# A graph layer's second product in three fp32r products, and row work of two norms moved to GpSimd

## The edit

The second product takes y and its weight each as a high fp32r part (ScalarE's copy) and a low one (VectorE's difference) and sums three products; the parts lie in buffers that are free in this phase. GpSimd makes the first norm's rows and two of the four tiles of the second norm's; `nmean` is written by ScalarE. The first norm's statistics are taken four units ahead instead of three, and the loads of `x` are issued before those of the attention's weights and of the MLP. In the diff "..." marks what is left out.

```diff
@@ GpSimd @@
+            def first_rows(k):
+                pool.wait_ge(ln_rstd[0], k + 1)
+                if k >= 2:
+                    pool.wait_ge(y_done, UB * (k - 1))
+                for i in range(UT):
+                    ins = pool.tensor_scalar(xn_a[k % 2][:, i, :], x_all[:, UT * k + i, :], centre[:, i:i + 1],
+                                             rstd[:, 0, i:i + 1], ALU.add, ALU.mult)
+                ins.then_inc(ln_rows[0], 1)
+
+            def last_rows(k):
+                pool.wait_ge(ln_rstd[1], k + 1)
+                for i in range(NT, UT):
+                    ins = pool.tensor_scalar(xn_all[:, UT * k + i, :], x_all[:, UT * k + i, :], nmean[:, i:i + 1],
+                                             rstd[:, 1, i:i + 1], ALU.add, ALU.mult)
+                ins.then_inc(ln1_late_rows, 1)
+
             def add_bias(k):
                 pool.wait_ge(ln_rows[0], k + 1)
-                pool.tensor_tensor(unit(x_all, k), unit(x_all, k),
-                                   bias_bc.unsqueeze(1).to_broadcast([P, UT, D]), ALU.add).then_inc(bias_added, 1)
...
+                for b in range(UB):
+                    ins = pool.tensor_tensor(half(x_all, k, b), half(x_all, k, b),
+                                             bias_bc.unsqueeze(1).to_broadcast([P, NT, D]), ALU.add)
+                ins.then_inc(bias_added, 1)
+
+            for k in range(UNITS):
+                first_rows(k)
                 add_bias(k)
+                if k >= 4:
+                    last_rows(k - 4)
+            for k in range(UNITS - 4, UNITS - 1):
+                last_rows(k)
@@ ScalarE @@
             def spread(n, k):
 
+                if n == 1:
+                    act.wait_ge(x1_added, UB * (k + 1))
+                    if after(k, 1):
+                        act.wait_ge(ln1_late_rows, k)
+                    act.activation(nmean[:], sums[:], ACT.Copy, scale=-1.0 / D).then_inc(ln_moments[n], 1)
                 act.wait_ge(ln_moments[n], k + 1)
...
-                for i in range(UT):
+                for i in range(NT if n == 1 else UT):
                     ins = act.activation(xn_all[:, UT * k + i, :], x_all[:, UT * k + i, :], ACT.Identity,
@@ TensorE @@
                     for h in range(NT):
-                        for e in range(DT):
+                        steps = [(e, y, w) for y, w in PRODUCTS for e in range(DT)]
+                        for i, (e, y, w) in enumerate(steps):
                             mm = pe.matmul(psum[:, G[b], h * D:(h + 1) * D],
-                                           y_t[par][:, b, e, h * P:(h + 1) * P], gnn_w_sb[:, e, :],
-                                           start=e == 0, stop=e == DT - 1)
+                                           y_t[par][y][:, b, e, h * P:(h + 1) * P], gnn_parts[w][:, e, :],
+                                           start=i == 0, stop=i == len(steps) - 1)
@@ VectorE @@
+            def invert(n, k):
+                dve.wait_ge(ln_std[n], k + 1)
+                if after(k, 1):
+                    dve.wait_ge(ln_rows[n], k)
+                    if n == 1:
+                        dve.wait_ge(ln1_late_rows, k)
+                dve.reciprocal(rstd[:, n], std[:, n]).then_inc(ln_rstd[n], 1)
...
             def see_amax(k):
                 dve.wait_ge(ln_rows[1], k + 1)
+                dve.wait_ge(ln1_late_rows, k + 1)
...
                 add_gnn(k)
...
-                mean(1, k)
-                if nxt3:
-                    first_norm(k + 3, 1 - par, j3)
+                if nxt4:
+                    first_norm(k + 4, par, j4)
+                if nxt2:
+                    low_y(k + 2, par, 0)
                 if after(k, 1):
                     see_amax(k - 1)
+                invert(1, k)
+                if nxt4:
+                    invert(0, k + 4)
...
-                scale_and_shift(1, k)
-                if nxt3:
-                    first_rows(k + 3, 1 - par)
-
-            for k in range(3):
+                if nxt2:
+                    low_y(k + 2, par, 1)
+
+            for k in range(4):
                 first_norm(k, k % 2, k // 2)
-                first_rows(k, k % 2)
+                invert(0, k)
                 if k == 1:
...
+                    dve.wait_ge(weights_high, 1)
+                    low(gnn_parts[1].rearrange("p e d -> p (e d)"), gnn_w_sb[:].rearrange("p e d -> p (e d)"),
+                        gnn_parts[0].rearrange("p e d -> p (e d)"), weights_low)
+                    for u in range(2):
+                        for b in range(UB):
+                            low_y(u, u, b)
```

More of the change, by code:

```diff
@@ L150, in adj_ffn_kernel @@
         shift = sb("shift", [P, 4, UT])
+        centre = shift[:, 0]
         std = sb("std", [P, 4, UT])
@@ L177, in adj_ffn_kernel @@
         xn_a = [tiles(buf_n), tiles(buf_w)]
-        y_t = [b[:].rearrange("p (b e n) -> p b e n", b=UB, e=DT) for b in (buf_m, buf_t)]
+        y_t = [[b[part][:].rearrange("p e b n -> p (e b n)").rearrange("p (b e n) -> p b e n", b=UB, e=DT) for part in (0, 1)]
+               for b in (xn_t, qk_t)]
+        gnn_parts = [v_sb[part][:, 0].rearrange("p e d -> p (e d)").rearrange("p (e d) -> p e d", e=DT) for part in (0, 1)]
         wq_sb, wk_sb = (buf_r[:, i * DT * D:(i + 1) * DT * D].rearrange("p (e d) -> p e d", e=DT) for i in (0, 1))
@@ L274, in adj_ffn_kernel @@
         x1_added, amax_seen = sem("x1_added"), sem("amax_seen")
-        prep_done, prep_moved = sem("prep_done"), sem("prep_moved")
+        prep_done = sem("prep_done")
+        y_low, ln1_late_rows = sem("y_low"), sem("ln1_late_rows")
         amax_parts, amax_spread, amax_all, amax_ready = (
@@ L343, in _ @@
             sp.dma_start(ffn_w_sb[:], rows_of(ffn_w)).then_inc(ffn_loaded, 16)
-            for dst, src in ((wq_sb, wq), (wk_sb, wk), (adj_nat[:], adj)):
-                sp.dma_start(dst, rows_of(src)).then_inc(att_loaded, 16)
-            sp.dma_start(mlp_sb[:], mlp).then_inc(mlp_loaded, 16)
             with sp.Fori(1, UNITS // 2) as j:
@@ L352, in _ @@
                     sp.dma_start(unit(x_all, 2 * j + par), unit(x_rows, 2 * j + par)).then_inc(x_loaded[par], 16)
+            for dst, src in ((wq_sb, wq), (wk_sb, wk), (adj_nat[:], adj)):
+                sp.dma_start(dst, rows_of(src)).then_inc(att_loaded, 16)
+            sp.dma_start(mlp_sb[:], mlp).then_inc(mlp_loaded, 16)
             def store(k):
@@ L403, in _ @@
             pool.wait_ge(gnn_loaded, 32)
+            def first_rows(k):
[12 more added lines that the diff above has]
+                ins.then_inc(ln1_late_rows, 1)
             def add_bias(k):
                 pool.wait_ge(ln_rows[0], k + 1)
-                pool.tensor_tensor(unit(x_all, k), unit(x_all, k),
-                                   bias_bc.unsqueeze(1).to_broadcast([P, UT, D]), ALU.add).then_inc(bias_added, 1)
-            add_bias(0)
-            with pool.Fori(1, UNITS) as k:
+                for b in range(UB):
[4 more added lines that the diff above has]
+                first_rows(k)
                 add_bias(k)
+                if k >= 4:
+                    last_rows(k - 4)
+            for k in range(UNITS - 4, UNITS - 1):
+                last_rows(k)
             def scale_up(k):
@@ L533, in _ @@
             root(0, 0)
+            act.wait_ge(gnn_loaded, 32)
+            act.copy(gnn_parts[0].rearrange("p e d -> p (e d)"),
+                     gnn_w_sb[:].rearrange("p e d -> p (e d)")).then_inc(weights_high, 1)
             def move_y(k, par, b):
                 act.wait_ge(y_done, UB * k + b + 1)
-                act.copy(y_t[par][:, b].rearrange("p e n -> p (e n)"), psum[:, Y[b], :]).then_inc(y_moved, 1)
+                act.copy(y_t[par][0][:, b].rearrange("p e n -> p (e n)"), psum[:, Y[b], :]).then_inc(y_moved, 1)
             def phase_a(k, par, final=None):
                 nxt2 = final is None or final + 2 < UNITS
-                nxt3 = final is None or final + 3 < UNITS
+                nxt4 = final is None or final + 4 < UNITS
                 if final == UNITS - 1:
@@ L548, in phase_a @@
                 spread(1, k)
-                if nxt3:
-                    root(0, k + 3)
+                if nxt4:
+                    root(0, k + 4)
                 if nxt2:
@@ L555, in _ @@
             root(0, 1)
[L556 to L560, removed]
+            for k in range(2):
+                for b in range(UB):
+                    move_y(k, k, b)
+            for k in (2, 3):
+                root(0, k)
             act.wait_ge(wv_loaded, 16)
@@ L563, in _ @@
             phase_a(0, 0)
-            with act.Fori(0, UNITS // 2 - 2) as j:
+            with act.Fori(0, UNITS // 2 - 3) as j:
                 phase_a(2 * j + 1, 1)
                 phase_a(2 * j + 2, 0)
-            for k in range(UNITS - 3, UNITS):
+            for k in range(UNITS - 5, UNITS):
                 phase_a(k, k % 2, final=k)
@@ L764, in y_part @@
                     if after(k, 1):
-                        pe.wait_ge(y_moved, UB * (k - 1) + b + 1)
```

(76 more changed lines are left out.)

## What the kernel has to compute

```python
def _layernorm(x, axis=-1, eps=1e-05):
    m = jnp.mean(x, axis=axis, keepdims=True)
    v = jnp.var(x, axis=axis, keepdims=True)
    return (x - m) / jnp.sqrt(v + eps)

def _L0_gnn_ref(x, adj, weight, bias):
    y = jnp.einsum('nm,bmd->bnd', adj, x)
    out = jnp.einsum('bnd,do->bno', y, weight) + bias
    return out

x = x + _L0_gnn_ref(_layernorm(x), adj, L0_gnn_weight, L0_gnn_bias)
x = x + _L0_ffn_ref(_layernorm(x), L0_ffn_weight)   # quantised by the largest value of all of its norm
x = x + _L1_gnn_ref(_layernorm(x), adj, L1_gnn_Wq, L1_gnn_Wk, L1_gnn_Wv)
x = x + _L1_ffn_ref(_layernorm(x), L1_ffn_W, L1_ffn_b)
```

## Baseline

| what | before |
|---|---|
| time, median of 3 | 499.06 us (498.25 to 500.32) |
| the profiled execution | 498.42 us, span 496.7 us |
| 60 to 80 us (first phase): PE, DVE, ACT, POOL busy, of 20 us | 19.52, 19.22, 14.98, 6.55 us |
| granted TensorE clock there | 1.00 |
| one unit's y on PE (L768, 16 instructions, from 22.37 us) | 3.72 us |
| one unit's second product on PE (L780, 16 instructions, from 18.52 us) | 3.62 us |
| DVE: one unit's rows of the first norm (L1103, from 65.32 us) | 1.38 us |
| DVE: nmean of a unit (L1109, from 60.70 us) | 1.17 us |
| DVE: a low part of 128x512, once in the phase (L1125) | 684 ns |
| first addition of the GNN to x (L1194) | at 22.75 us |

### Its profile

The page is one execution under the profiler, slowest core; times in us unless marked ns, Lnnn a source line. Parts: engine busy times, 40 slices in busy tenths (PEclk is TensorE's granted clock), DMA queues, the critical chain, the costliest instruction groups (busy, mean ns, idle before and its releaser), DMA issues.

```text
span 496.7 us, 9736 instructions
## 1 busy us (share of the span) xinstructions
PE 426.6 (86%) x2814; PEld 374.0 (75%) x2814; DVE 421.9 (85%) x1123; ACT 323.5 (65%) x780; POOL 241.5 (49%) x248
## 2 busy tenths in 40 slices
PE   6999999999876799999999999999989994778930
PEld 6888778778765689888988889988988894665510
DVE  3899999999888688999999999999997767957646
ACT  1287787787532477878778778878787874438700
POOL 2423323323000578779877897979875355200000
PEclk9999999999978899999999999999999998599975
DMA  8775000000000000110011101110111111100006
GB/s 264 272 235 168 0 0 0 0 0 0 2 0 0 1 1 3 37 37 22 15 37 37 37 0 37 37 37 6 31 37 38 38 37 38 38 1 1 0 3 84
DMA packets 35812, 20.28 MB, mean 41 GB/s; under 512 B 17360, under 2 KB 35664, under 8 KB 35664
## 3 DMA queue, kind: packets, MB, share of 16 engines
q1 hardware_dynamic: 35104, 19.38, 13.6%
q10 hardware_dynamic: 688, 0.66, 0.6%
HBM read 11.64 MB, written 8.39 MB: 40 GB/s over the span
## 4 chain that ended last, share of the span: by engine, by line
DVE 41%; PE 27%; issue 14%; ACT 13%; DVEq 2%; DMA 1%; ACTq 1%; POOL 1%
DVE stats L1079 8%; PE psum L884 6%; ACT buf_n L592 4%; DVE buf_t L1274 3%; PE psum L840 3%; DVE amax_u L1202 3%; DVE x_all L1194 3%; PE psum L768 3%; ACT q_t L598 2%; ACT qk_t_high L607 2%; PE psum L873 2%; DVE xn_t_low L1125 2%; DVE mv L1086 2%; PE psum L898 2%; DVE buf_r L1335 2%
## 5 line engine op out<-in xcount | busy, mean ns | idle before, releaser
L462 POOL TENSOR_TENSOR rel_low<-buf_r,rel_high 128x256 fp32r<-128x256 f32 x64 | 58.0, 928 | 42.9 <-ACT rel_high L616 42.4
L407 POOL TENSOR_TENSOR x_all<-x_all,q_rows 128x1024 f32 (+1 forms) x16 | 37.9, 2371 | 80.2 <-DVE buf_n L1103 43.6
L527 ACT ACTIVATE xn_all<-x_all,shift,rstd (+1 forms) x120 | 62.2, 594 | 1.4 <-DVE shift L1121 1.1
L516 ACT ACTIVATE xn_all<-x_all,nmean (+1 forms) x120 | 59.6, 501 | 2.0 <-DVE nmean L1109 0.7
L1079 DVE BATCH_NORM_STATS2 stats<-x_all 128x6 f32 (+1 forms) x136 | 47.4, 408 | 7.2 <-DMA x_all<-in_x 6.6
L448 POOL TENSOR_TENSOR x_all<-x_all,xn_all (+1 forms) x32 | 41.0, 1301 | 6.7 <-DVE xn_all L1103 4.3
L431 POOL TENSOR_SCALAR buf_m<-buf_m 128x512 f32<-128x512 f32 x28 | 16.7, 616 | 47.6 <-DVE buf_m L1132 47.6
L592 ACT ACTIVATE buf_n<-x_all,shift,rstd 128x256 f32 (+1 forms) x60 | 31.2, 591 | 13.3 <-DVE shift L1118 13.3
L440 POOL TENSOR_TENSOR q_rows<-buf_t,buf_m 128x512 bf16<-128x512 f32 x28 | 37.4, 1355 | 4.6 <-DVE buf_t L1274 4.6
L616 ACT CAST rel_high<-buf_r 128x512 fp32r<-128x512 f32 x32 | 19.9, 621 | 27.3 <-DVE buf_r L1335 27.3
L768 PE MATMUL psum<-adj_t,buf_n 128*128 128x256 f32 x128 | 29.7, 385 | 3.8 <-DVE buf_n L1103 3.8
(11 more groups left out here) (222 smaller groups left out, 1320.8 us busy)
## 6 DMA issues: line engine op xcount, KB each, us to landing
x_all<-in_x SPq DMA_DIRECT2D x16, 512.0 KB, 4.3
out<-x_all SPq DMA_DIRECT2D x20, 256.0 KB, 2.4
out<-x_all SPq DMA_DIRECT2D x16, 192.0 KB, 2.4
mlp_sb<-in_mlp SPq DMA_DIRECT2D x1, 1255.5 KB, 12.1
adj_t<-in_adj_turned ACTq DMA_DIRECT2D x1, 256.0 KB, 4.4
gnn_w_sb<-in_gnn_w ACTq DMA_DIRECT2D x1, 256.0 KB, 6.4
q_t<-in_wv_turned SPq DMA_DIRECT2D x1, 256.0 KB, 8.7
ffn_w_sb<-in_ffn_w SPq DMA_DIRECT2D x1, 256.0 KB, 9.0
```

The costliest lines, as they stand in the source:

```text
L407: pool.tensor_tensor(unit(x_all, k), unit(x_all, k), bias_bc.unsqueeze(1).to_broadcast([P, UT, D]), ALU.add).then_inc(bias_added, 1)
L462: ins = pool.tensor_tensor(rel_t[1][:, b, m], rel_32[:, b, m], rel_t[0][:, b, m].bitcast(F32), ALU.subtract)
L516: ins = act.activation(xn_all[:, UT * k + i, :], x_all[:, UT * k + i, :], ACT.Square, bias=nmean[:, i:i + 1], accum_out=squares[:, i:i + 1])
L527: ins = act.activation(xn_all[:, UT * k + i, :], x_all[:, UT * k + i, :], ACT.Identity, scale=rstd[:, n, i:i + 1], bias=shift[:, n, i:i + 1])
```

## Expected

A closed loop of three engines, not any engine, was to set the pace: 0.9 us more a unit for eleven units, +10; start about +5; last four units -2. Forecast 512 us, range 503 to 523.

## Timing with the edit

Run time went up by 5.4%.

The kernel after the change takes 526.4 us (median of four runs, 523.74 to 527.52); the kernel before took 498.65 us beside it. The ratio is 1.054, with a 95% interval from 1.050 to 1.059. The profiled execution took 526.46 us, with a span of 524.7 us.

A forecast was written before the change was run, and what follows sets the result against it.

The forecast's parts named there:

- this very loop: First phase: ScalarE's nmean, GpSimd's queue and VectorE's reciprocals wait in a closed loop, one turn per unit, setting the pace.
- the longer start: Before the first addition: a fourth norm, the split of the weights and four low parts add about 5 us.
- the size of a turn: One turn of the three-engine loop per unit: 8.3 us, at the lower bound 7.8; +10 us over eleven units.
- the six row operations of GpSimd: GpSimd's rows on 256 columns within the turn: at least 0.31 us each, likely about 0.4, so 2.4 us for six.
- The bias: GpSimd's bias addition within the loop's turn, taken at 2.35 us.
- The ScalarE and VectorE part: In the turn: nmean 0.2 us, squares and root until the reciprocal 2.62, reciprocal to end of second reciprocal 0.57.
- the last units: End of the first phase: the last four units have no first rows to wait for, run at VectorE's pace, -2 us.
- VectorE's own work: First phase, per unit: without four row operations and the mean, with two low parts, it falls to about 6.7 us.
- a loop of 6.9 us: Strongest way to the other side: GpSimd's narrow rows overlap, VectorE's saving shows, about 493 us; faster had chance 0.13.
- Three products as 24 fp32r matmuls: TensorE's second product: two fp32r products start every 0.24 us, so 24 take 2.9 us where fp32 took 3.62.

## Afterwards

### Why the prediction was right in direction and wrong in size

**The main cause.** The change closes a loop through three engines. ScalarE may write unit k's negated mean (nmean) only when GpSimd has read unit k-1's for its late rows, the two tiles of the second norm that it makes; those late rows stand in GpSimd's queue behind the first rows and the bias of unit k+3; these wait for VectorE's reciprocals of unit k-1, which wait for ScalarE's squares of k-1. One turn took 9.34 us in the trace after, where a unit took 7.4 us before, while no engine was busy for more than 15.6 of 20 us. Moving the late rows to the front of the same queue, with no work changed, left +1.1 us (two runs) over the kernel before in place of +27.8; a second buffer for the mean, with the queue unchanged, left +8.0 us. Both ways of opening the loop bring a unit to 7.8 us. The second product back in fp32 left the loop at 9.34 us a unit and the loss at +25.8 us, so the new products are not what costs.

**What the prediction had right.** It said that the kernel becomes slower because of this very loop, with these operations in this order, and that the loop rather than an engine sets the pace. It put the longer start, for a fourth norm, the split of the weights and four low parts, at about 5 us; the first addition came 5.8 us later. With the second product in fp32, so without the split and the low parts, it came 2.6 us earlier again; what makes up the other 3.1 us no run divides.

**The step that failed: the size of a turn.** The prediction put it at 8.3 us, 0.9 us more than before, for +10 us over eleven units. It measured 9.34 us, and the eleven turns came to +21.5 us. The term that was mis-sized is the six row operations of GpSimd. It took 0.31 us for 256 columns as the lower bound, half of the 0.616 us that another GpSimd operation took for 512 columns, and 0.4 us as the likely case, 2.4 us for six. One row operation measured 0.54 us (2.17 us for four) and six took 3.27 us: +0.9 us a turn. The bias, now in two halves, took 2.54 us in place of 2.35: +0.2 us. The ScalarE and VectorE part was right: 2.86 us from nmean to the reciprocal against 2.82 forecast, 0.57 us from there to GpSimd.

Why a row takes 0.54 us stays open. Two rows took 1.11 us from 142.24 us on, when VectorE stood idle, so VectorE does not slow them. The bias in two instructions took 0.19 us more than in one; if that is what one more instruction costs, 256 columns of the 0.616 us operation would take (0.616 - 0.19) / 2 + 0.19 = 0.40 us, an estimate and the very number of the prediction. The rest would lie in what else differs: the rows take their scalars from memory, the other operation had constants. No run separates the two. The Trainium skill, "GPSIMD Engine Reference", section 2.1 Instruction dispatch, says that each instruction is broadcast to eight cores, dispatched by software on each, at tens of cycles for an indirect call, and complete when all eight are done. The trace agrees only in so far as the split bias took longer than the whole one.

**The step that had the wrong sign: the last units.** They were forecast to gain 2 us, because they wait for no first rows. They lost 3.8 us (22.7 us from unit 12 to unit 15 in place of 19.0). One more turn was at the loop's pace, 9.1 us in place of 7.4. The two units behind it took 6.9 and 6.8 us in place of 6.1 and 5.4, and took that with the late rows moved to the front too, so this part is not the loop's. In both, VectorE's reciprocal, which now stands ahead of its weight work, waited for the squares, for 1.0 and 1.5 us; that this order is what costs is read off the trace, as no run put it back. The size of the turn and the last units together are 17 us of the distance between the forecast and the measured loss: 21.5 in place of 10, and 3.8 in place of -2. The start adds 0.8, and the unchanged later phases took 2.9 us back.

**The gain that was forecast behind the loop.** The prediction put VectorE's own work at 6.7 us a unit and named a loop of 6.9 us as the way to a faster kernel, at about 493 us. Its own terms give less: 7.41 - 1.38 - 1.17 + 2 x 0.69 = 6.2 us, and 6.2 us a unit is what VectorE was busy for after the change (33.32 of the 50 us from 60 to 110, at 9.34 us a unit). Opening the loop alone did not bring the gain: with the late rows first the pace was 7.8 us and the kernel no faster than before. VectorE's centre, four elements a partition that hold the first norm's negated means, lasted 1.28 us and ended with GpSimd's bias additions (77.98 and 77.96 us). It counts as busy time, so that VectorE looked nearly full. Before the change nmean had lasted 1.17 us in the same way. The prediction had seen that wait, taken it away with nmean, and not seen that centre brings the same kind of operation back on the same engine. With the late rows first and centre on ScalarE the kernel took 486.75 us against 492.8 before, at 6.40 us a unit: the saving was there, behind two waits. The Trainium skill, "SBUF — State Buffer", section SBUF: two separate sides, says that GpSimd and VectorE share a pair of SBUF ports as an exclusive lock: a VectorE operation in a two-port mode and a GpSimd operation do not share it, whichever starts first has it for its whole instruction and the other is blocked. The trace agrees in its times: centre took 0.17 us with GpSimd idle (at 7.48 us after the change), and with the late rows first 1.28 us when it was issued at 76.70 us, as GpSimd's second bias half began (half of 2.54 us after 75.42 is 76.69). It shows when the operation ended, not the port.

**TensorE.** Three products as 24 fp32r matmuls at two in 0.24 us were forecast at 2.9 us a unit against 3.62, and the pairs start 0.24 us apart in the trace after. It paid nothing after the change, since TensorE waited. With both waits gone it showed as busy for all of the 50 us from 60 to 110, at 6.40 us a unit; with y at 3.72 and the fp32 product at 3.62 us a unit would have needed 7.3. That last comparison is an estimate from the kernel before; no run had both waits open and the fp32 product.

### What to carry to other kernels

When work moves to an engine with slack, follow what waits for it: an operation put at the end of an in-order queue that frees a single buffer can close a loop over several engines, and its turn is the sum of all operations on it, whatever the busy shares say. Look for a tiny operation with a large idle time in front of it and ask which queue its releaser stands in; putting the short, awaited operation first, or giving the buffer a second copy, may be all that is needed. A wait can also hide in the duration of a tiny operation that lasts far longer beside another engine than alone. Size narrow operations by a row of the same width and form: half the columns need not be half the time.

### What the runs showed of the hardware

- A GpSimd row operation on 128x256 fp32 with two scalars from memory took 0.54 us, also with VectorE idle (1.11 us for two), one on 128x512 with constants 0.616 us. A bias addition on 128x1024 took 2.35 us, and 2.54 us as two on 128x512.
- A VectorE tensor_scalar on 128x4 lasted 0.17 us with GpSimd idle and up to 1.3 us beside a GpSimd addition, ending with it; the same negation took 0.19 us on ScalarE; VectorE's low part with an operand from PSUM took 0.66 us beside the same addition, no longer than without it.
- TensorE's mean granted clock fell to 0.91 from 60 to 80 us after the change, where TensorE stood idle for 2.64 us before 63.57 and for 1.32 us before 72.92, so a part of the stretch ran at the lower of its two levels (1.2 and 2.4 GHz); with the late rows first it was 1.00 again. Behind a wait of 2.68 us, at 85.02 us, the fp32r pairs started 0.42 us apart in place of 0.24. It cost nothing there: no step of the loop's turn from 72.09 to 81.43 us is TensorE's.
